# Leaving out the twelve identity products ahead of the turning of the second norm's rows

### What does this kernel compute?

```python
x = x + tanh(g_xattn[0]) * xattn(layernorm(x), ctx_1024, Wq, bq, Wk, bk, Wv, bv, Wo, bo, ...)
x = x + tanh(g_ffn[0]) * ffn(layernorm(x), W1, b1, W2, b2)

def ffn(x, W1, b1, W2, b2):
    h = relu(einsum('bsd,fd->bsf', x, quantize(W1)) + b1)
    return einsum('bsf,df->bsd', h, quantize(W2)) + b2
```

### Which lines change?

`warm.3` is taken out of TensorE's list of steps; nothing else is touched.

```diff
 PE_STEPS = """
...
     expo.41 expo.42 op0.1 expo.43 expo.44 pv.9 expo.45 expo.46 expo.47 pv.10 pv.11 op0.2 op0.3 op1.0 op1.1 op1.2 op1.3
-    warm.3 yt.0 f1.0 f1.1 f1.2 yt.1 f1.3 f1.4 f1.5 f1.6 f1.7 f2.0 f2.1 f2.2 f2.3
+    yt.0 f1.0 f1.1 f1.2 yt.1 f1.3 f1.4 f1.5 f1.6 f1.7 f2.0 f2.1 f2.2 f2.3
 """
```

### What did one profiled run look like?

How to read it: one execution, slowest core, us unless ns; L and a number is a source line. 1 busy time by engine, 2 the same in 40 slices (tenths; PEclk the granted TensorE clock), 3 DMA queues, 4 the chain that set the end, 5 groups by cost and what they waited for, 6 DMA issues and landing times.

```text
span 145.7 us, 3369 instructions; the slowest of 8 cores (142.8 to 145.7 us)
## 1 busy us (share of the span) xinstructions
PE 125.7 (86%) x1274; PEld 93.4 (64%) x1274; DVE 112.3 (77%) x260; ACT 97.1 (67%) x192; POOL 49.6 (34%) x69
## 2 busy tenths in 40 slices
PE   4924987879999698999999899997868799999992
PEld 4924964549644276756875566654424599999991
DVE  2338697997989967799989999999958985945411
ACT  3004999878856508999997999898998467650000
POOL 3013522118830007902091547007097567000000
PEclk9998799999999959999999999999999999999999
DMA  4899999999998799100597000200000100001111
GB/s 91 159 248 284 380 279 291 270 407 305 286 221 201 233 277 297 43 0 0 126 305 178 9 0 0 63 4 2 0 0 15 53 7 0 4 0 32 36 32 32
DMA packets 5704, 18.82 MB, mean 129 GB/s; under 512 B 1246, under 2 KB 2142, under 8 KB 4664
## 3 DMA queue, kind: packets, MB, share of 16 engines
q1 hardware_dynamic: 5304, 17.46, 42.2%
q0 software_dynamic: 384, 1.15, 3.3%
HBM read 15.06 MB, written 0.46 MB: 107 GB/s over the span
## 4 chain that ended last, share of the span: by engine, by line
PE 47%; DVE 20%; ACT 12%; issue 7%; DMA 6%; POOL 4%; SPq 2%; DVEq 0%; ACTq 0%; POOLq 0%
PE ps_fill L556 29%; PE ps_fill L777 9%; DMA work<-ctx_in 6%; PE ps_score L664 5%; ACT work L862 4%; DVE row_max L983 3%; DVE wk_parts L372 2%; DVE o_norm L1003 2%; ACT x_normed L880 2%; DVE stats L935 2%; DVE wk_parts L382 2%; PE ps_pv L711 2%; PE ps_exp L692 2%; SPq L505 1%; POOL w_ternary L406 1%
## 5 line engine op out<-in xcount | busy, mean ns | idle before, releaser
L983 DVE TENSOR_REDUCE row_max<-ps_score 112x2 f32<-112x750 f32 x32 | 29.9, 935 | 5.0 <-PE ps_score L664 4.9
L862 ACT ACTIVATE work<-ps_exp 125x448 f32<-125x448 f32 x48 | 23.2, 547 | 2.3 <-PE ps_exp L692 1.0
L556 PE MATMUL ps_fill<-wv_parts,ctx_t 128*125 128x256 f16 x144 | 19.4, 288 | 0.0
L556 PE MATMUL ps_fill<-ctx_t,wk_parts 128*128 128x375 f16 x96 | 17.2, 323 | 1.8 <-DVE wk_parts L467 1.2
L556 PEld LDWEIGHTS ps_fill<-wv_parts,ctx_t 128*125 128x125 f16 x144 | 16.6, 143 | 1.7 <-issue 1.7
L372 POOL TENSOR_TENSOR wk_parts<-work 125x224 f32<-125x224 f32 x16 | 11.5, 740 | 17.8 <-DVE wk_parts L382 17.0
L880 ACT ACTIVATE x_normed<-w_raw 128x1024 f32<-128x1024 f32 x16 | 16.9, 1056 | 0.1
L391 ACT ACTIVATE w_raw<-w_raw,inverse_scale 128x1024 int32<-128x1024 f32 x15 | 16.9, 1156 | 0.0
L692 PE MATMUL ps_exp<-q_stack,k_stack 100*128 100x224 f16 x96 | 14.3, 262 | 0.9 <-ACT work L862 0.7
L556 PE MATMUL ps_fill<-w_raw,work 128*112 128x256 f16 x128 | 14.1, 273 | 0.0
L664 PE MATMUL ps_score<-k_stage,q_stage 32*112 32x375 f16 x64 | 11.9, 368 | 2.5 <-DVE row_max L983 2.3
(11 more groups left out here) (124 smaller groups left out, 207.5 us busy)
## 6 DMA issues: line engine op xcount, KB each, us to landing
w_raw<-w1t SPq DMA_DIRECT2D x4, 1024.0 KB, 20.3
w_raw<-w2t SPq DMA_DIRECT2D x4, 1024.0 KB, 9.6
k_stack<-k_stage POOLq DMA_DIRECT2D x12, 93.8 KB, 7.8
k_stack<-k_stage SPq DMA_DIRECT2D x12, 93.8 KB, 4.6
w_raw<-w_k SPq DMA_DIRECT2D x2, 512.0 KB, 11.7
w_raw<-w_q SPq DMA_DIRECT2D x2, 512.0 KB, 13.1
w_raw<-w_v SPq DMA_DIRECT2D x2, 512.0 KB, 17.7
w_raw<-w_o SPq DMA_DIRECT2D x2, 512.0 KB, 15.3
```

The lines of the kernel that those rows point to most:

```text
L556: done = pe.matmul(out_ap, left(a, c), right(b, c), start=first and n == 0, stop=last and n == total - 1)
L862: on.activation(probs[:, i % PROBS, :], ps_exp[0:KR, i % 3, 0:2 * NQ], ACT.Exp, scale=EXP_SCALE).then_inc(exp_done, 1)
L983: on.tensor_reduce(row_max[:, c, t, s, 2 * pair:2 * pair + 2], ps_score[0:HQ, :, 0:KH], AX.X, ALU.max) \
```

### How fast was the old version?

| what | value |
|---|---|
| time, median of 3 | 149.5 us (146.25 to 161.36) |
| profiled execution's own time | 147.51 us |
| its span on the slowest core (core 2) | 145.7 us |
| spans of the 8 cores | 142.8 to 145.7 us |
| mean granted clock of the cores | 0.976 to 0.988 |
| TensorE's products busy | 125.7 us, 86% of the span |
| VectorE busy | 112.3 us, 77% |
| ScalarE busy | 97.1 us, 67% |
| GpSimd busy | 49.6 us, 34% |
| share of `f1` products (L777) in the chain that ended last | 9% |

### Faster or slower?

New time over old: 1.0153, so slower.

The kernel became slower, by less than 2%: over five executions each, 1.0153 of the time before, with a 95% interval of 1.0104 to 1.0203 (medians 149.49 us against 146.75 us; the five executions of before put its median below the 149.5 us of the first three). Timed again later, twelve executions against 23, the same kernel took 1.0061 of before (1.0015 to 1.0106). The two intervals barely touch.

The account below looks back on a forecast made before the run. VectorE and GpSimd, not TensorE, were taken to set the pace where the change acts. About 147 us undisturbed, 0 us direct gain and 1.3 us for a clock fall made 148.3 us, range 146.0 to 150.8.

Parts of the forecast that it names:

- No direct gain, since the products only filled a wait: First tile's transposes wait for VectorE's x_normed; removing the twelve identity products takes 0.83 us from TensorE, 0 us from the path.
- TensorE would stand still for 0.92 us: Between the output weight's last product and the first tile's transposes, TensorE idles 0.92 us instead of about 0.2.
- The clock may fall, and would hit products on the path: At the feed-forward products, which nothing hides: a clock fall on at least one core that matters, slightly likelier than not.
- A fall costs 1.3 us: Loss from one clock fall, taken from twelve value products: 2.82 us at the lower level against 1.52 later.
- the forecast's way to over 2% slower: Clock low twice as long, or falling again in the following products: about 150.3 us; slower by over 2%, chance 0.18.
- What the change adds is idle time, and the lull brings the fall: Just before the feed-forward products: added TensorE idle time, a lull after which the granted clock can drop to 0.50.
- 147 plus 1.3 makes 148.3 us: Whole kernel: about 147 us undisturbed, no direct gain, 1.3 us for a clock fall; within 2% of before, chance 0.77.
- The rival that any edit of TensorE's program would cost as much: Thirteen-product control's rival: an earlier shift costs time, 1.004 to 1.012 of before, 10% of cores or more at 0.968 or less.

### Why was the prediction right that the clock may fall, and wrong in what sets it off and in its sum?

The main cause of the outcome: without the twelve identity products TensorE's granted clock fell to 0.50, 1.2 GHz, on some of the eight cores just as the feed-forward products began. Where it fell, the first 96 of them took 6.50 us; where it held, 4.88 us. Nothing hides these 1.62 us, and the slowest core sets the time. The kernel without the products took 1.0153 of the time before in a first timing (medians 149.49 against 146.75 us) and 1.0061 in a second.

- "No direct gain, since the products only filled a wait": right. The first tile's transposes started 1.77 us behind the start of the last output products with the products and without them; both times they waited for VectorE's norm.
- "TensorE would stand still for 0.92 us": right to the hundredth. The trace shows 0.92 us.
- "The clock may fall, and would hit products on the path": right, and too cautious. It was called slightly likelier than not on at least one core that matters. A core with a mean clock of 0.968 or less and a span under 147 us is one that fell here, as far as profiles show. In all 16 executions without the products that were counted, at least one core was so marked; in the kernel before it was 1 core in 42 executions.
- "A fall costs 1.3 us": mis-sized, it cost 1.62 us. The price was taken from twelve value products that ran at the lower level, 2.82 us against 1.52 for twelve others of the same shape. Those twelve were not all that ran while the clock was low: the two score products behind them took 0.56 us, against 0.36 us at the full clock. The feed-forward products run back to back through the whole low stretch and lost 1.62 us. A second fall or one twice as long, the forecast's way to over 2% slower, didn't come: all nine cores that fell in the three profiles without the products took 6.45 to 6.50 us, and all nine were granted 1.00 from 119 to 143 us.
- "What the change adds is idle time, and the lull brings the fall": this step failed. With the twelve products put behind the transposes, the idle time of 0.91 us stayed, and the clock held on all eight cores. With no products and the norm made earlier (VectorE no longer waits for GpSimd), the idle time shrank to 0.35 us, and the clock fell on four of eight. With six products in place of twelve it was 0.58 us, and the clock held everywhere. So it was the products' own work that held the clock, on either side of the transposes. The waiting counts at most as a part: the shorter wait without products brought fewer low cores over all executions, 13 of 88 against 44 of 128.
- "147 plus 1.3 makes 148.3 us": this sum failed as a forecast of the change. Its base was sound, 146.75 us by five executions and 147.05 and 147.11 us in later timings. But 148.3 us stood below the 149.5 us that three executions had given as the time before, and so read as a gain, while the argument was for a loss and the measured time went up. The loss came out at 1.0153 and, in the second timing, 1.0061 of before, that is 2.2 us (0.0153 x 146.75) and 0.9 us (0.0061 x 147.11), with the forecast of 1.3 us between them. So the middle of the two is close to the forecast, but by luck too, since neither size is known well. The first median after, 149.49 us, is higher than a single fall makes it; its slowest core had a span of 147.7 us, as long as those of cores that lost time earlier in the program, but no trace of that execution shows it.

The rival that any edit of TensorE's program would cost as much is out for the ratio: with thirteen identity products in place of twelve the kernel took 1.0000 of before (0.9967 to 1.0034). What stays open is which property of TensorE's work just before it begins the feed-forward products decides; only products of one kind, in two places and four counts, were tried. And the stretch was sparse already: waits of up to 1.35 us and of 0.61 us for VectorE, ahead of the last two groups of output products, stand in the kernel before as in the others, and the products held the clock in spite of them.

The Trainium skill ("TensorE: Matmul & The Clock Gate", section "What's actually happening") says that the throttled state is the default, that activity of TensorE releases it, and that the watch on it runs free and doesn't restart with a kernel. On the last point the traces agree so far as they reach: the program without the products fell on four of eight cores in one profiled execution and on one of eight in another.

### What carries over to other kernels?

Products that nobody reads can earn their keep in a wait: before taking them out, look at what runs right behind them, and whether the clock of a core falls elsewhere in the same trace after TensorE had little to do. Price such a fall on the work that it will hit (here 1.62 us for back-to-back products), and judge it by all cores and many executions, since it comes on some cores only and the slowest one counts. Half as many products, or the same ones a step later, may hold the clock as well; here both did, on all eight cores of a profiled execution.

### What did the runs show that was not expected?

Two cores of about 148 us had lost their time from 53 to 64 us, far ahead of the place of the change. In a second profile of the kernel without the products core 7 took 148.2 us; TensorE waited 2.44 us there for a copy of the queries, and then the clock fell:

```profile
55.88 0.73 PE L692 MATMUL ps_exp<-q_stack,k_stack 100*128 100x224 f16 x6 [2.44 <-DMA q_stack<-q_stage]
```

The stretches of that core:

```profile
52.00:56.00 4.00, 1.56 (x15) 1.18 (x14) 2.21 (x4) 1.24 (x2) 0.00 (x0) 1.00 1.01 283
56.00:60.00 4.00, 3.93 (x24) 2.29 (x23) 1.87 (x4) 3.73 (x8) 3.08 (x5) 0.71 0.61 250
60.00:64.00 4.00, 4.00 (x20) 3.35 (x19) 2.00 (x4) 2.09 (x4) 2.34 (x3) 0.50 0.06 27
```

With thirteen products it came too: core 5, at 147.7 us, waited 2.34 us for the same copy and was granted 0.90 from 56 to 60 us and 0.67 from 60 to 64 us. On core 7 the late transfer cost twice, once as a wait and once as a lower clock behind it.

Also, on core 1 of the first trace after, one rounding step of VectorE took far longer than its like, while GpSimd ran beside it, and put off the second tile's norm, so that the transposes waited 0.52 us. From the timeline of that core:

```profile
112.22 0.69 DVE L406 TENSOR_SCALAR w_ternary<-w_raw 128x1024 f16<-128x1024 int32 x1
...
115.16 2.48 DVE L406 TENSOR_SCALAR w_raw<-w_raw 128x1024 f16<-128x1024 int32 x1
...
115.51 0.57 POOL L1117 TENSOR_TENSOR rstd<-rstd,minus_half 112x1 f32<-112x1 f32 x1
116.04 1.06 POOL L406 TENSOR_SCALAR w_raw<-w_raw 128x1024 f16<-128x1024 int32 x1
...
119.09 0.60 PE L764 MATMUL ps_exp<-ident,x_normed 112*128 112x112 f32 x4 [0.52 <-DVE x_normed L960]
```

That core's clock held and it still ended 0.7 us later than one without either loss (33.71 us from the last output products to the end, against 32.97 us on core 3). It isn't an effect of the change: the same step took 2.64 us on core 2 with thirteen products and 2.66 us on core 0 with the twelve behind the transposes. Its cause wasn't tried.
